# Feed-forward residual: x goes through TensorE's accumulation instead of VectorE's add

## The chip, the cores and the metric

The kernel runs on one core of a Trainium2 chip, as one program. Its time is the device time of one execution in microseconds (us). A core has TensorE (PE in the profile; its weight loads are PEld), VectorE (DVE), ScalarE (ACT), GpSimd (POOL) and the queues that issue transfers (SP). The engines run each their own stream of instructions and wait for each other on semaphores.

## The reference

A layer of a hybrid model on x of 4096 rows and 256 channels, all in float32:

```
x = x + time_mix(layernorm(x))
x = x + ffn(layernorm(x))
x = x + gated_recurrence(layernorm(x))
x = x + ffn(layernorm(x))
```

The feed-forward step stands in it twice, with the same weights. `Q` is a blockwise FP4 quantise and dequantise in blocks of 16:

```
gate, y = Q(h) @ Q(w_gate).T, Q(h) @ Q(w_up).T      # 256 -> 704, h = layernorm(x)
return Q(silu(gate) * y) @ Q(w_down).T              # 704 -> 256
```

The change touches only how its result is added to x.

## The kernel before, in words

Five stages stand one behind the other, each a block that all engines leave together: the time mix (with its result in HBM), the quantising of the feed-forward weights, the first feed-forward step (FFN1), the recurrence, and the second (FFN2). From FFN1 on, x stands in SBUF as `X`, 32 tiles of 128 rows by 256 channels. `build_ffn` walks it in 16 pairs of tiles (j = 0 to 15). Nothing schedules the instructions: each engine's order is written out by hand, with loops for the middle pairs, and `Steps` turns a named step of pair j into the semaphore value to wait for.

For pair j, by engine and line:

- DVE `norm(j)` (L1315 to L1323) takes mean and variance, POOL makes the scale, ACT `norm(j)` (L1395) writes the normalised `xn`.
- DVE `pre(j)` quantises `xn` into `xq` (lines 1145 to 1167 of `Quantiser.emit`). PE `pre(j)` transposes it into `pxT` (L1447), ACT copies that to `xqT` (L1400).
- PE `gate_up(j, t)` (L1458, 8 matmuls, 16 records of 352 columns) makes gate and up of tile t in the PSUM tensor `gu`. ACT takes the silu (L1404), DVE `gated(j, t)` multiplies it with up into `hh` (L1339). `gu` is single: the next `gate_up` waits for that multiply.
- DVE `post(j)` quantises `hh` into `hq`. PE `post(j)` transposes `hq` into `phT` (L1472), ACT copies that into `hqT` (L1412, L1416), and PE multiplies it with the down weights `WD` into `pdn` (L1481), 6 matmuls for each of the two tiles. Five of the six have 128 rows of contraction, the last has 64.
- DVE `result(j)` adds `pdn` to the pair's part of `X` (L1354). In FFN2 the SP queue stores that part to HBM (L1296) when the add is done.

The streams are shifted against each other. PE's loop over j holds `gate_up(j, 1)`, `post(j - 1)`, `pre(j + 1)`, `gate_up(j + 1, 0)`. DVE's holds `gated(j, 0)`, `pre(j + 1)`, `norm(j + 2)`, `gated(j, 1)`, `post(j)`, `result(j - 1)`. ACT's holds `silu(j, 1)`, `post(j - 1)`, `norm(j + 2)`, `pre(j + 1)`, `silu(j + 1, 0)`.

Of the kernel before, what the change touches and what calls it, by code (L numbers as in the profile page):

```python
# [9 lines left out]
ALU = mybir.AluOpType  # L10
ACT = mybir.ActivationFunctionType
# [1232 lines left out]
def build_ffn(nc, name, X, WG, WD, ID, x_loaded=None, store=None):  # L1244


    with ExitStack() as ctx:
# [3 lines left out]
        def sem(n):  # L1251
            return ctx.enter_context(nc.semaphore(f"{name}_{n}"))

        PAIR, PAIRS, FH = 2, TILES // 2, FF // 2
# [5 lines left out]
        hqT = sb("hqT", [P, PAIR, len(FK), P])  # L1260
# [5 lines left out]
        pdn = ctx.enter_context(nc.psum_tensor(f"{name}_pdn", [P, PAIR, C], F32))  # L1266
# [12 lines left out]
        vpost = Steps(sem("post_vector"), quanth.steps())  # L1279
        ppost = Steps(sem("post_tensor"), [f"hT{t}{n}" for t in pair for n in range(2)] + ["down"])  # L1280
        apost = Steps(sem("post_scalar"), [f"hT{t}{n}" for t in pair for n in range(2)])
        vout = Steps(sem("results"), ["out"])
        setup = sem("setup")
        stored = sem("stored")

        def tiles(j):
            return X[:, bass.ds(j * (PAIR * C), PAIR * C)].rearrange("p (n c) -> p n c", c=C)

        with nc.Block() as block:
            @block.sync  # L1290
            def _(e):
                if store is not None:
                    dst = store.rearrange("(n p) c -> p n c", p=P)
                    with e.Fori(0, PAIRS) as j:
                        e.wait_ge(vout.sem, vout.at(j, "out"))
                        e.dma_start(dst[:, bass.ds(j * PAIR, PAIR), :], tiles(j)).then_inc(stored, 16)  # L1296
                    e.wait_ge(stored, 16 * PAIRS)

# [8 lines left out]
            @block.vector  # L1307
            def _(e):
                def norm(j, first=False):

                    if not first:

                        e.wait_ge(anorm.sem, anorm.at(j - 1, "xn1"))
                    for t in pair:
                        vnorm.done(e.bn_stats(bn[:, t, :], tiles(j)[:, t, :]), f"bn{t}")  # L1315

                    e.wait_ge(vnorm.sem, vnorm.at(j, "bn1"))
                    vnorm.done(e.memset(veps[:, :], 0.0), "vz")
                    for t in pair:
                        vnorm.done(e.bn_aggr(mv[:, t, :], bn[:, t, :]), f"mv{t}")  # L1320
                    e.wait_ge(vnorm.sem, vnorm.at(j, "mv1"))
                    vnorm.done(e.tensor_scalar(veps[:, :], mv[:, :, 1], LN_EPS, None, ALU.add), "veps")
                    vnorm.done(e.tensor_scalar(nmean[:, :], mv[:, :, 0], -1.0, None, ALU.mult), "nmean")  # L1323

                def pre(j, first=False):

                    e.wait_ge(anorm.sem, anorm.at(j, "xn1"))

                    def free():

                        e.wait_ge(ppre.sem, ppre.at(j - 1, "xT"))

                    quant.emit(e, vpre, j, xn[:, :], xq[:, :], free=None if first else free)

                def gated(j, t):

                    e.wait_ge(ptile[t].sem, ptile[t].at(j, "up"))
                    e.wait_ge(atile[t].sem, atile[t].at(j, "silu"))
                    vtile[t].done(e.tensor_tensor(hh[:, t * FF:t * FF + FF].rearrange("p (n f) -> p n f", f=FH),  # L1339
                                                  sg[:, :].rearrange("p (n f) -> p n f", f=FH),  # L1340
                                                  gu[:, 2:4, 0:FH], ALU.mult), "h")

                def post(j, first=False):
                    e.wait_ge(vtile[1].sem, vtile[1].at(j, "h"))

                    def free():

                        e.wait_ge(ppost.sem, ppost.at(j - 1, "hT11"))

                    quanth.emit(e, vpost, j, hh[:, :], hq[:, :], free=None if first else free)  # L1350

                def result(j):
                    e.wait_ge(ppost.sem, ppost.at(j, "down"))
                    vout.done(e.tensor_tensor(tiles(j), tiles(j), pdn[:, :, :], ALU.add), "out")  # L1354

                e.memset(mhalf[:, :], -0.5).then_inc(setup, 1)
                e.wait_ge(setup, 1)
                if x_loaded is not None:
                    e.wait_ge(x_loaded, 16 * LOADS)

                norm(0, True)
                pre(0, True)
                norm(1)
                gated(0, 0)
                pre(1)
                norm(2)
                gated(0, 1)
                post(0, True)
                with e.Fori(1, PAIRS - 2) as j:
                    gated(j, 0)  # L1370
                    pre(j + 1)
                    norm(j + 2)
                    gated(j, 1)
                    post(j)
                    result(j - 1)
                gated(PAIRS - 2, 0)
                pre(PAIRS - 1)
                gated(PAIRS - 2, 1)
                post(PAIRS - 2)
                result(PAIRS - 3)  # L1380
                gated(PAIRS - 1, 0)
                gated(PAIRS - 1, 1)
                post(PAIRS - 1)
                result(PAIRS - 2)
                result(PAIRS - 1)

            @block.scalar
            def _(e):
                def norm(j, first=False):
                    e.wait_ge(pool.sem, pool.at(j, "shift"))  # L1390
                    if not first:

                        e.wait_ge(vpre.sem, vpre.at(j - 1, "xxn"))
                    for t in pair:
                        anorm.done(e.activation(xn[:, t * C:t * C + C], tiles(j)[:, t, :], ACT.Identity,  # L1395
                                                bias=shift[:, t:t + 1], scale=rstd[:, t:t + 1]), f"xn{t}")

                def pre(j):
                    e.wait_ge(ppre.sem, ppre.at(j, "xT"))
                    apre.done(e.activation(xqT[:, :, :, :], pxT[:, :, :, :], ACT.Copy), "xT")  # L1400

                def silu(j, t):
                    e.wait_ge(ptile[t].sem, ptile[t].at(j, "gate"))
                    atile[t].done(e.activation(sg[:, :].rearrange("p (n f) -> p n f", f=FH), gu[:, 0:2, 0:FH],  # L1404
                                               ACT.Silu), "silu")

                def post(j):
                    for t in pair:
                        for n in range(2):
                            e.wait_ge(ppost.sem, ppost.at(j, f"hT{t}{n}"))  # L1410
                            full = 3 - n
                            ins = e.activation(hqT[:, t, 3 * n:3 * n + full, :], phT[:, n, 0:full * P].rearrange(  # L1412
                                "p (k t) -> p k t", t=P), ACT.Copy)
                            if n:
                                rest = FK[-1][1]
                                ins = e.activation(hqT[0:rest, t, 5, :], phT[0:rest, n, 2 * P:3 * P], ACT.Copy)  # L1416
                            apost.done(ins, f"hT{t}{n}")

                norm(0, True)
                norm(1)  # L1420
                pre(0)
                silu(0, 0)
                silu(0, 1)
                norm(2)
                pre(1)
                silu(1, 0)
                with e.Fori(1, PAIRS - 2) as j:
                    silu(j, 1)
                    post(j - 1)
                    norm(j + 2)  # L1430
                    pre(j + 1)
                    silu(j + 1, 0)
                silu(PAIRS - 2, 1)
                post(PAIRS - 3)
                pre(PAIRS - 1)
                silu(PAIRS - 1, 0)
                silu(PAIRS - 1, 1)
                post(PAIRS - 2)
                post(PAIRS - 1)

            @block.tensor
            def _(e):
# [20 lines left out]
                def post(j, first=False):  # L1463
                    e.wait_ge(vpost.sem, vpost.at(j, "hq"))
                    for t in pair:
                        for n in range(2):
# [3 lines left out]
                            for m in range(3):  # L1470
                                k0, kn = FK[3 * n + m]
# [2 lines left out]
                            ppost.done(ins, f"hT{t}{n}")  # L1474
                    if not first:

                        e.wait_ge(vout.sem, vout.at(j - 1, "out"))
                    for t in pair:
                        e.wait_ge(apost.sem, apost.at(j, f"hT{t}1"))
                        for m, (k0, kn) in enumerate(FK):  # L1480
                            ins = e.matmul(pdn[:, t, :], hqT[0:kn, t, m, :], WD[0:kn, m, :], start=m == 0,  # L1481
                                           stop=m == len(FK) - 1)
                    ppost.done(ins, "down")

# [331 lines left out]
```

## Time and profile before

| | |
|---|---|
| median of 3 runs | 2428.28 us (2425.74 to 2437.92) |
| the profiled execution | 2434.83 us, span 2433.0 us |
| TensorE's mean granted clock | 0.763 of full speed |
| busy, share of the span | PE 72%, PEld 50%, DVE 72%, ACT 33%, POOL 7% |
| FFN1, from its first DVE instruction to its last | about 1542 to 1894 us |
| FFN2, the same | about 2080 to 2430 us |

The span is the time between the first and the last recorded instruction. The busy shares are means over all five stages. PE's busy time counts pipelined matmuls whose ends are modelled, so the starts of its rows are safer to subtract than their ends. "x16" behind a row counts records, and a float32 matmul makes two of them, a transpose one.

### The profile page before, as it was taken

What the parts mean: (1) busy time and instruction counts of PE and PEld (TensorE: products, weight loads), DVE (VectorE), ACT (ScalarE), POOL (GpSimd) and SP (SyncE); (2) the same over time, 40 slices, a digit from 0 to 9 for tenths busy, and PEclk for the clock granted to TensorE, in tenths of its full rate; (3) what the DMA queues carried; (4) which work ended last, traced back from release to release, by engine and by line L of the source; (5) the groups of instructions that cost most, each with busy time, mean ns of one, the idle gap of its engine ahead of it and who ended that gap; (6) DMA issues with size and microseconds to landing.
All of it is one profiled execution on the core that took longest, in us unless ns stands there. A gap on an engine that the chain in (4) does not pass through costs nothing. (4 is left out here: it accounts for less than half of the span.)

```text
span 2433.0 us, 62300 instructions
## 1 busy us (share of the span) xinstructions
PE 1747.3 (72%) x25378; PEld 1222.0 (50%) x25378; DVE 1759.6 (72%) x3602; ACT 800.9 (33%) x1488; POOL 173.0 (7%) x212
## 2 busy tenths in 40 slices
PE   3766766766676676676676743488888688588887
PEld 2544544544554454454454532355555566355555
DVE  3756866766866766766765864799998466699996
ACT  3324424424324423424324320222222466222221
POOL 0100110110010010010010000000000122000000
PEclk8766675675675675675775665699999899799999
DMA  1000000000000000000000003000000000000000
GB/s 59 6 16 2 15 15 2 15 15 3 15 15 3 15 15 3 15 15 3 15 15 3 11 11 111 0 0 0 0 0 0 18 0 0 1 13 13 13 13 18
DMA packets 22653, 30.55 MB, mean 13 GB/s; under 512 B 1184, under 2 KB 21792, under 8 KB 22048
## 3 DMA queue, kind: packets, MB, share of 16 engines
q1 hardware_dynamic: 22432, 27.02, 3.4%
q8 instruction: 210, 3.44, 0.6%
q14 instruction: 11, 0.09, 0.0%
HBM read 18.63 MB, written 8.39 MB: 11 GB/s over the span
## 5 line engine op out<-in xcount | busy, mean ns | idle before, releaser
L1458 PE MATMUL ffn_gu<-WG,ffn_xqT 128*128 128x352 f32 x1024 | 331.6, 478 | 73.5 <-DVE ffn_hh L1339 42.3
L1458 PEld LDWEIGHTS ffn_gu<-WG,ffn_xqT 128*128 128x128 f32 x1024 | 195.3, 196 | 199.8 <-DVE ffn_hh L1339 60.3
L530 DVE TENSOR_TENSOR tm_Xp<-tm_Xp,tm_tmp 128x30 f32<-128x30 f32 (+14 forms) x480 | 205.6, 428 | 16.5
L1481 PE MATMUL ffn_pdn<-WD,ffn_hqT 128*128 128x256 f32 (+1 forms) x768 | 191.2, 394 | 0.0
L530 DVE TENSOR_TENSOR tm_tmp<-tm_Mp,tm_Xp 128x30 f32<-128x30 f32 (+14 forms) x480 | 158.0, 329 | 12.3
L849 PE MATMUL mixps<-tm_SS,tm_AT 32*32 32x32 f32 x2048 | 61.5, 234 | 138.8 <-DVE tm_SS L530 57.0
L1481 PEld LDWEIGHTS ffn_pdn<-WD,ffn_hqT 128*128 128x128 f32 (+1 forms) x768 | 136.5, 191 | 45.5 <-issue 31.8
L849 PE MATMUL mixps<-tm_xm,tm_mix_weights 128*128 128x256 f32 (+1 forms) x576 | 139.4, 388 | 8.8 <-POOL tm_xm L325 7.9
L849 PE MATMUL mixps<-tm_AQm,tm_BK 64*32 64x256 f32 x2048 | 135.3, 601 | 13.5 <-ACT tm_AQm L668 13.5
L1404 ACT ACTIVATE ffn_sg<-ffn_gu 128x704 f32<-128x704 f32 x64 | 48.5, 757 | 273.9 <-PE ffn_gu L1458 273.9
L530 DVE TENSOR_TENSOR tm_SS<-mixps,tm_Hs 128x64 f32<-128x64 f32 x128 | 28.7, 224 | 145.6 <-PE mixps L849 144.9
L849 PE MATMUL mixps<-tm_MBh,tm_ZN 32*32 32x96 f32 x4096 | 115.0, 359 | 20.5 <-issue 20.5
L849 PEld LDWEIGHTS mixps<-tm_SS,tm_AT 32*32 32x32 f32 x2048 | 44.9, 137 | 165.6 <-issue 164.5
L849 PEld LDWEIGHTS mixps<-tm_xm,tm_mix_weights 128*128 128x128 f32 (+1 forms) x576 | 101.4, 184 | 43.4 <-POOL tm_xm L325 24.3
L849 PE MATMUL mixps<-tm_R,tm_Mp 32*32 32x32 f32 x4096 | 65.5, 239 | 63.4 <-DVE tm_Mp L566 42.2
L1689 PE MATMUL recps<-rec_xrT,rec_weights 128*128 128x256 f32 x384 | 96.8, 413 | 16.0 <-ACT rec_xrT L1642 16.0
L668 ACT ACTIVATE tm_AQm<-tm_AQ,tm_mix_consts 128x512 f32<-128x512 f32 x128 | 81.9, 711 | 64.1 <-DVE tm_AQ L363 64.0
L366 DVE SCALAR_TENSOR_TENSOR tm_xm<-mixps,tm_mix_weights,tm_xx 128x256 f32<-128x256 f32 x128 | 55.5, 473 | 65.6 <-PE mixps L849 65.5
L849 PEld LDWEIGHTS mixps<-tm_R,tm_Mp 32*32 32x32 f32 x4096 | 62.5, 145 | 75.2 <-issue 75.2
L849 PEld LDWEIGHTS mixps<-tm_AQm,tm_BK 64*32 64x32 f32 x2048 | 58.7, 160 | 77.8 <-issue 74.9
L849 PE MATMUL mixps<-tm_MKh,tm_VN 32*32 32x96 f32 x2048 | 71.0, 359 | 36.6 <-issue 36.6
L1689 PEld LDWEIGHTS recps<-rec_xrT,rec_weights 128*128 128x128 f32 x384 | 78.7, 209 | 31.7 <-issue 16.2
(234 smaller groups left out, 3510.3 us busy)
## 6 DMA issues: line engine op xcount, KB each, us to landing
tm_xres<-x SPq DMA_DIRECT2D x16, 256.0 KB, 2.7
tm_xin<-x SPq DMA_DIRECT2D x16, 256.0 KB, 3.1
after_time_mix<-tm_xres SPq DMA_DIRECT2D x16, 256.0 KB, 2.1
X<-after_time_mix SPq DMA_DIRECT2D x4, 1024.0 KB, 12.1
out<-X SPq DMA_DIRECT2D x16, 256.0 KB, 2.1
tm_mix_weights<-mix SPq DMA_DIRECT2D x1, 2380.0 KB, 8.5
w_gu_raw<-wgu SPq DMA_DIRECT2D x1, 1408.0 KB, 6.3
rec_weights<-rec SPq DMA_DIRECT2D x1, 1026.0 KB, 4.9
```

Source lines behind the costliest of these rows:

```text
L366: fvec.done(e.scalar_tensor_tensor(out=out, in0=a, scalar=s, in1=b, op0=op0, op1=op1), name)
L530: vec.done(e.tensor_tensor(out, a, b, op), name)
L668: fact.done(e.activation(out, a, func, bias=bias, scale=scale), name)
L849: return e.matmul(out, lhsT, rhs, start=start, stop=stop, **more)
L1404: atile[t].done(e.activation(sg[:, :].rearrange("p (n f) -> p n f", f=FH), gu[:, 0:2, 0:FH], ACT.Silu), "silu")
L1458: ins = e.matmul(gu[:, chunk, 0:FH], xqT[:, t, h, :], WG[:, h, chunk, :], start=h == 0, stop=h == HF - 1)
L1481: ins = e.matmul(pdn[:, t, :], hqT[0:kn, t, m, :], WD[0:kn, m, :], start=m == 0, stop=m == len(FK) - 1)
L1689: ins = e.matmul(ps[1 + n][:, h, :], w_in[:, kc, n * C + h * P:n * C + h * P + P], xrT[:, kc, :], start=kc == 0, stop=kc == HF - 1)
```

## The change

The add on DVE goes (`result` in the vector block). PE's `post(j)` now opens each tile's accumulation in `pdn` with one more matmul, whose weights are the identity `ID` (128x128) and whose moving operand is the tile of `X` (128x256). The six matmuls with `WD` follow with `start=False`. A `result` on ACT copies `pdn` into `X`, by one activation a pair. The semaphore `results` is now counted by ACT. PE and SP wait for it in the same places as before, but PE's wait now stands ahead of the first identity matmul.

```
-        vout = Steps(sem("results"), ["out"])
+        aout = Steps(sem("results"), ["out"])
...
-                def result(j):
-                    e.wait_ge(ppost.sem, ppost.at(j, "down"))
-                    vout.done(e.tensor_tensor(tiles(j), tiles(j), pdn[:, :, :], ALU.add), "out")
...
+                def result(j):
+                    e.wait_ge(ppost.sem, ppost.at(j, "down"))
+                    aout.done(e.activation(tiles(j), pdn[:, :, :], ACT.Copy), "out")
...
                     norm(j + 2)
                     pre(j + 1)
                     silu(j + 1, 0)
+                    result(j - 1)
                 silu(PAIRS - 2, 1)
                 post(PAIRS - 3)
                 pre(PAIRS - 1)
                 silu(PAIRS - 1, 0)
+                result(PAIRS - 3)
                 silu(PAIRS - 1, 1)
                 post(PAIRS - 2)
+                result(PAIRS - 2)
                 post(PAIRS - 1)
+                result(PAIRS - 1)
...
-                        e.wait_ge(vout.sem, vout.at(j - 1, "out"))
+                        e.wait_ge(aout.sem, aout.at(j - 1, "out"))
                     for t in pair:
+                        e.matmul(pdn[:, t, :], ID[:, :], tiles(j)[:, t, :], start=True, stop=False)
                         e.wait_ge(apost.sem, apost.at(j, f"hT{t}1"))
                         for m, (k0, kn) in enumerate(FK):
-                            ins = e.matmul(pdn[:, t, :], hqT[0:kn, t, m, :], WD[0:kn, m, :], start=m == 0,
+                            ins = e.matmul(pdn[:, t, :], hqT[0:kn, t, m, :], WD[0:kn, m, :], start=False,
                                            stop=m == len(FK) - 1)
```

On PE, in the loop of `build_ffn`, from the last transposes of `phT` to the transposes of the next pair, the order before:

```order
L1472 MATMUL ffn_phT<-ID,ffn_hq 64x128
L1481 MATMUL ffn_pdn<-WD,ffn_hqT 128x256 [waits ffn1_post_scalar,ffn1_results]
L1481 MATMUL ffn_pdn<-WD,ffn_hqT 128x256 x5
L1479 REGISTER_ALU
L1481 MATMUL ffn_pdn<-WD,ffn_hqT 128x256 [waits ffn1_post_scalar]
L1444 ISA
L1447 MATMUL ffn_pxT<-ID,ffn_xq 128x128 [waits ffn1_pre_vector]
```

The same place in the changed kernel:

```order
L1472 MATMUL ffn_phT<-ID,ffn_hq 64x128
L1479 ISA [waits ffn1_results]
L1479 MATMUL ffn_pdn<-X,ID 128x256
L1482 MATMUL ffn_pdn<-WD,ffn_hqT 128x256 [waits ffn1_post_scalar]
L1482 MATMUL ffn_pdn<-WD,ffn_hqT 128x256 x5
L1479 ISA
L1480 REGISTER_ALU
L1444 ISA
L1447 MATMUL ffn_pxT<-ID,ffn_xq 128x128 [waits ffn1_pre_vector]
```

Each tile's group of six matmuls has a seventh in front of it (the second group's rows read like the first's and are not repeated), and the address of the tile in `X` is worked out by a sequencer instruction ahead of it.

On ACT, at the end of the same loop (`ffn_sg` is the silu's output), the order before:

```order
L1400 ACTIVATE ffn_xqT<-ffn_pxT 128x512 [waits ffn1_pre_tensor]
L1403 ISA
L1404 ACTIVATE ffn_sg<-ffn_gu 128x704 [waits ffn1_first_tensor]
L1427 REGISTER_ALU
L1427 COMPARE_AND_BRANCH
L1404 ACTIVATE ffn_sg<-ffn_gu 128x704 [waits ffn1_second_tensor]
```

And in the changed kernel:

```order
L1392 ACTIVATE ffn_xqT<-ffn_pxT 128x512 [waits ffn1_pre_tensor]
L1395 ISA
L1396 ACTIVATE ffn_sg<-ffn_gu 128x704 [waits ffn1_first_tensor]
L1412 REGISTER_ALU
L1413 ISA [waits ffn1_post_tensor]
L1413 ACTIVATE X<-ffn_pdn 128x512
L1423 REGISTER_ALU
L1423 COMPARE_AND_BRANCH
```

The copy stands behind the silu of tile 0 of pair j + 1 and ahead of everything of the next turn.

## Rows read from the trace of the kernel before

**Rows 1.** The page's part 1: busy time, share of span, instructions

```profile
PE 1747.3 (72%) x25378; PEld 1222.0 (50%) x25378; DVE 1759.6 (72%) x3602; ACT 800.9 (33%) x1488; POOL 173.0 (7%) x212
```

**Rows 2.** Windows: length, busy PE, PEld, DVE, ACT, POOL, clock, DMA share, GB/s

```profile
1604.15:1845.75 241.60, 215.81 (x864) 142.06 (x864) 231.44 (x361) 61.00 (x132) 10.61 (x24) 1.00 0.00 0
2140.32:2381.93 241.61, 215.81 (x864) 142.07 (x864) 231.45 (x361) 61.02 (x132) 10.60 (x24) 1.00 0.04 13
```

**Rows 3.** Timeline of DVE, end of one turn of FFN2's loop: start, us, instruction

```profile
2218.72 1.63 DVE L1167 TENSOR_TENSOR ffn_hq<-ffn_hq,ffn_h_scale 128x1408 f32<-128x1408 f32 x1
2220.27 0.68 DVE L1354 TENSOR_TENSOR X<-X,ffn_pdn 128x512 f32 x1
2220.86 0.88 DVE L1339 TENSOR_TENSOR ffn_hh<-ffn_sg,ffn_gu 128x704 f32<-128x704 f32 x1
```

**Rows 4.** Timeline of PE, the same turn; in brackets idle before, and releaser

```profile
2201.66 5.00 PE L1458 MATMUL ffn_gu<-WG,ffn_xqT 128*128 128x352 f32 x16 [1.21 <-DVE ffn_hh L1339]
2206.50 0.82 PE L1472 MATMUL ffn_phT<-ID,ffn_hq 128*128 128x128 f32 x6
2207.57 0.97 PE L1472 MATMUL ffn_phT<-ID,ffn_hq 128*128 128x128 f32 x6 [0.25 <-ACT ffn_hqT L1412]
2208.38 5.93 PE L1481 MATMUL ffn_pdn<-WD,ffn_hqT 128*128 128x256 f32 x24
2215.59 5.00 PE L1458 MATMUL ffn_gu<-WG,ffn_xqT 128*128 128x352 f32 x16 [0.69 <-ACT ffn_xqT L1400]
2221.80 5.00 PE L1458 MATMUL ffn_gu<-WG,ffn_xqT 128*128 128x352 f32 x16 [1.21 <-DVE ffn_hh L1339]
```

**Rows 5.** Timeline of ACT, the same turn and the start of the next

```profile
2218.26 0.76 ACT L1404 ACTIVATE ffn_sg<-ffn_gu 128x704 f32<-128x704 f32 x1 [2.72 <-PE ffn_gu L1458]
2224.47 0.76 ACT L1404 ACTIVATE ffn_sg<-ffn_gu 128x704 f32<-128x704 f32 x1 [5.46 <-PE ffn_gu L1458]
```

**Rows 6.** Timeline of PE and DVE, FFN1, around the first loop turn

```profile
1589.93 0.82 PE L1472 MATMUL ffn_phT<-ID,ffn_hq 128*128 128x128 f32 x6
...
1604.15 0.89 DVE L1339 TENSOR_TENSOR ffn_hh<-ffn_sg,ffn_gu 128x704 f32<-128x704 f32 x1 [1.04 <-PE ffn_gu L1458]
1605.09 5.00 PE L1458 MATMUL ffn_gu<-WG,ffn_xqT 128*128 128x352 f32 x16 [1.07 <-DVE ffn_hh L1339]
1609.93 0.82 PE L1472 MATMUL ffn_phT<-ID,ffn_hq 128*128 128x128 f32 x6
```

**Rows 7.** Lines L1481, L1354, L1400 alone: ns min/median/max, first and last start

```profile
L1481 PE MATMUL ffn_pdn<-WD,ffn_hqT x768: 376/379/635, 1591.8 to 2429.1; 128*128 128x256 f32 x192
L1354 DVE TENSOR_TENSOR X<-X,ffn_pdn x32: 679/680/690, 1602.4 to 2429.6; 128x512 f32 x26, 128x512 f32<-128x512 f32 x6
L1400 ACT ACTIVATE ffn_xqT<-ffn_pxT x32: 573/597/599, 1554.8 to 2396.1; 128x512 f32<-128x512 f32 x32
```

**Rows 8.** Timeline of PE, recurrence: float32 matmuls of 256 columns

```profile
1971.14 5.44 PE L1689 MATMUL recps<-rec_xrT,rec_weights 128*128 128x256 f32 x24 [1.01 <-ACT rec_xrT L1642]
1976.42 1.89 PE L1700 MATMUL recps<-rec_weights,rec_hT 128*128 128x256 f32 x8
```

**Rows 9.** Timeline of PEld (weight loads), FFN2: one tile's group in `pdn`

```profile
2208.27 2.03 PEld L1481 LDWEIGHTS ffn_pdn<-WD,ffn_hqT 128*128 128x128 f32 x10
2210.63 0.29 PEld L1481 LDWEIGHTS ffn_pdn<-WD,ffn_hqT 64*128 64x128 f32 x2 [0.33 <-issue]
2211.26 2.02 PEld L1481 LDWEIGHTS ffn_pdn<-WD,ffn_hqT 128*128 128x128 f32 x10 [0.33 <-issue]
```

**Rows 10.** Timeline of PE and DVE, the last three pairs of FFN2

```profile
2387.70 0.82 PE L1472 MATMUL ffn_phT<-ID,ffn_hq 128*128 128x128 f32 x6
2407.61 0.82 PE L1472 MATMUL ffn_phT<-ID,ffn_hq 128*128 128x128 f32 x6
2420.12 3.08 PE L1472 MATMUL ffn_phT<-ID,ffn_hq 128*128 128x128 f32 x12 [4.70 <-DVE ffn_hq L1167]
2429.56 0.69 DVE L1354 TENSOR_TENSOR X<-X,ffn_pdn 128x512 f32<-128x512 f32 x1 [8.89 <-PE ffn_pdn L1481]
```

More of the change, by code:

```diff
@@ L1281, in build_ffn @@
         apost = Steps(sem("post_scalar"), [f"hT{t}{n}" for t in pair for n in range(2)])
-        vout = Steps(sem("results"), ["out"])
+        aout = Steps(sem("results"), ["out"])
         setup = sem("setup")
@@ L1294, in _ @@
                     with e.Fori(0, PAIRS) as j:
-                        e.wait_ge(vout.sem, vout.at(j, "out"))
+                        e.wait_ge(aout.sem, aout.at(j, "out"))
                         e.dma_start(dst[:, bass.ds(j * PAIR, PAIR), :], tiles(j)).then_inc(stored, 16)
@@ L1350, in post @@
                     quanth.emit(e, vpost, j, hh[:, :], hq[:, :], free=None if first else free)
-                def result(j):
-                    e.wait_ge(ppost.sem, ppost.at(j, "down"))
-                    vout.done(e.tensor_tensor(tiles(j), tiles(j), pdn[:, :, :], ALU.add), "out")
                 e.memset(mhalf[:, :], -0.5).then_inc(setup, 1)
@@ L1374, in _ @@
                     post(j)
-                    result(j - 1)
                 gated(PAIRS - 2, 0)
@@ L1379, in _ @@
                 post(PAIRS - 2)
-                result(PAIRS - 3)
                 gated(PAIRS - 1, 0)
@@ L1383, in _ @@
                 post(PAIRS - 1)
-                result(PAIRS - 2)
-                result(PAIRS - 1)
             @block.scalar
@@ L1417, in post, with result @@
                             apost.done(ins, f"hT{t}{n}")
+                def result(j):
+                    e.wait_ge(ppost.sem, ppost.at(j, "down"))
+                    aout.done(e.activation(tiles(j), pdn[:, :, :], ACT.Copy), "out")
                 norm(0, True)
@@ L1432, in _ @@
                     silu(j + 1, 0)
+                    result(j - 1)
                 silu(PAIRS - 2, 1)
@@ L1436, in _ @@
                 silu(PAIRS - 1, 0)
+                result(PAIRS - 3)
                 silu(PAIRS - 1, 1)
                 post(PAIRS - 2)
+                result(PAIRS - 2)
                 post(PAIRS - 1)
+                result(PAIRS - 1)
             @block.tensor
@@ L1475, in post @@
                     if not first:
-                        e.wait_ge(vout.sem, vout.at(j - 1, "out"))
+                        e.wait_ge(aout.sem, aout.at(j - 1, "out"))
                     for t in pair:
+                        e.matmul(pdn[:, t, :], ID[:, :], tiles(j)[:, t, :], start=True, stop=False)
                         e.wait_ge(apost.sem, apost.at(j, f"hT{t}1"))
                         for m, (k0, kn) in enumerate(FK):
-                            ins = e.matmul(pdn[:, t, :], hqT[0:kn, t, m, :], WD[0:kn, m, :], start=m == 0,
+                            ins = e.matmul(pdn[:, t, :], hqT[0:kn, t, m, :], WD[0:kn, m, :], start=False,
                                            stop=m == len(FK) - 1)
```

## The prediction

> **What bounds the kernel now.** The page's totals come first, and they mislead: DVE and PE are both busy for 72% of the span [rows 1], but these are means over five stages of which the change touches two. So I cut out the stretch of each feed-forward step in which the loop runs evenly, twelve pairs long [rows 2]. There PE's clock is 1.00, a pair takes 241.6 / 12 = 20.13 us, DVE is busy for 231.4 / 241.6 = 96% of it and PE for 89%. DVE is the bound by that view: the add of L1354 starts while the multiply behind the quantiser still ends, and the next multiply L1339 follows without a wait [rows 3].
>
> The share does not say how far behind PE is, and the change adds work there. PE's timeline of one pair [rows 4] has 2.15 us of idle: 1.21 for DVE's multiply, 0.25 for ACT's copy of the first transposes, 0.69 for ACT's copy of `xqT`. All three are steps of a ring: `gate_up(j, 1)`, transposes, down projection, transposes of `xq`, copy, `gate_up(j + 1, 0)`, DVE's multiply, and round again. PE could use only that part of the 1.21 us in which DVE is late. The `gate_up` that starts at 2215.59 ends at 2220.59, and DVE's multiply starts at 2220.86, so it stands at most 0.27 us behind [rows 3, 4].
>
> How much of that is real shows at the loop's first turn, where DVE was early: it waited 1.04 us for PE's `gate_up` before the multiply at 1604.15, and PE idled 1.07 us and not 1.21 [rows 6]. In that turn PE sets the pace. From one pair's first transposes to the next's it took 1609.93 - 1589.93 = 20.00 us. So PE's ring needs 20.00 us, DVE's 20.13, and **the slack of PE is 0.13 us a pair**. Both engines are at the bound.
>
> **What is removed.** The add on DVE is 0.68 us [rows 7], but DVE's rows overlap a little: from its start to the next start is 2220.86 - 2220.27 = 0.59 us [rows 3]. DVE's pair falls to 20.13 - 0.59 = 19.54 us. As PE's ring is 20.00, at most 0.13 us a pair of this can be had, even if all the rest were free.
>
> **What is added on PE.** Two matmuls a pair, with float32 operands of 128 rows and 256 columns, as the ones with `WD`. The 32 pairs have 12 of those each, 384 in all, and the trace has 768 records [rows 7], so each is two passes; the identity matmuls bring four passes a pair. A pass is priced by the distance of starts. In the recurrence 24 passes of this shape, all with 128 rows, run in 5.44 us with a last one of 0.38 us [rows 7, 8], which gives (5.44 - 0.38) / 23 = 0.220; the eight behind them give (1.89 - 0.38) / 7 = 0.216. In `pdn` itself a group of 12 passes goes from 2208.27 to 2211.26, 2.99 us or 0.249 a pass, but that holds the two gaps of 0.33 us around the 64-row matmul [rows 9], and the change adds no such matmul. I take 0.217. Four passes are **0.87 us**, with 0.85 to 1.00 (4 x 0.249) as the near bounds.
>
> Are they hidden? They stand behind the last transposes of `hq` and ahead of the groups with `WD`. PE has no idle time there now: transposes and `pdn` follow without one [rows 4]. The wait for ACT's copy, ahead of which each identity matmul could run, is met when PE comes to it. The wait for `results` ahead of the first has been met for long, since ACT's copy lies nearly 9 us ahead of it (below). A wait that is already met costs nothing visible: between the two lines of the recurrence one stands, and the starts are 0.22 us apart [rows 8]. So the 0.87 us goes into the ring whole.
>
> The row shows 0.217 us for a pass of 256 columns [rows 8]. The Trainium skill's page "TensorE: Matmul & The Clock Gate" (Back-to-back issue gap) states 262 cycles for 256 columns on the fast clock, which is 0.109 us. By it the two matmuls would cost 4 x 0.109 = 0.44 us, an estimate, and the kernel would end near 2438 us; the trace disagrees for these float32 passes, and I go by the row.
>
> **What is added on ACT.** One copy of 128x512 from PSUM. The same shape is L1400, 0.60 us [rows 7]. It comes behind the silu at 2218.26, that is from about 2219.0 to 2219.7, and the next silu starts at 2224.47 after 5.46 us of idle [rows 5]. Its `pdn` has been ready since 2208.38 + 5.93 = 2214.3 [rows 4]. It costs nothing, and would only do so if it ended over 4 us later. At the end of each step one copy is on the path, where the add was.
>
> **The sum, for one feed-forward step.** I count from the first transposes of `hq` of pair 0; nothing ahead of them changes.
> - Pair 0 to 1 is set by PE already [rows 6]: +0.87.
> - Pairs 1 to 13, twelve distances of 20.13: PE needs 20.00 + 0.87 = 20.87, DVE 19.54. Each grows by 0.74: +8.88.
> - Pair 13 to 14 took 2407.61 - 2387.70 = 19.91 [rows 10], less than PE's 20.00, so PE set it too: +0.87.
> - Pair 14 to 15 hangs on DVE's quantising after the last `gate_up`, and PE idles 4.70 us ahead of it [rows 10], which swallows the identity matmuls of pair 14: 0.
> - Behind the last transposes the whole down projection is on the path, then the last add, which waited 8.89 us [rows 10]: +0.87, and 0.60 for 0.68: -0.08.
>
> That is 11.41 us, and 22.8 us for both steps. With a price c for the two matmuls it is 2 x (15c - 1.64): fifteen places where c is paid, less 12 x 0.13 of slack and the 0.08. The profiled execution took 2434.83 us, its span 2433.0; it would become 2457.6. The median of the runs shown is 6.5 us lower, 2428.28, and the same sum on it gives **2451.1 us**, 0.94% slower. A measurement of this kernel tells about 0.5%, 12 us, from no change.
>
> **Rivals.**
> 1. *The identity matmuls are hidden (not slower).* Place: PE between the transposes of `hq` and the groups with `WD`, and the wait for ACT's copy there. If PE really stood still there, as the 0.25 us ahead of the second transposes shows it can, the matmuls would fill that time. With c = 0 the sum is 2 x (-1.64) = -3.3 us, 2425.0. The loss passes 12.1 us from c = 0.51 on; below that it is no change. Against it: no idle time in front of `pdn` [rows 4]. 5 in 100.
> 2. *The identity matmul is cheap (within 0.5%).* A transpose through the same `ID` makes one record, six for six [rows 4], not two. If a product with the identity did as well, or if a pass took half as long, c = 2 x 0.217 = 0.43 and the sum is 2 x (6.45 - 1.64) = +9.7 us: 2438. Against it: it is issued as an ordinary matmul. 8 in 100. The gap of 262 cycles in the Trainium skill, named above, gives the same sum.
> 3. *Each one breaks the stream.* The switch to and from the 64-row matmul costs 2.99 - 12 x 0.217 = 0.39 us a group [rows 9]. If the new weights, the address worked out ahead of them and the wait behind them cost as much once a pair, c = 1.26 and the loss is 34.5 us: 2463. If they do so at both tiles, c = 1.65: 2474. For it: the address must be ready in PE's sequencer first. Against: waits already met cost nothing in the recurrence. 9 in 100.
> 4. *Something ends faster than by 0.5%.* PE's ring would have to fall by over 0.4 us a pair, and nothing in the change shortens it. 2 in 100.
>
> **How the numbers follow.** The forecast has 76 in 100; its own range, c from 0.85 to 1.00, is 2450.5 to 2455. The range goes down to the second rival, 2437, and up to the nearer form of the third, 2463; what lies outside is the first rival, the double form of the third, and the last. Faster 0.02; same 0.14 (the first two rivals, and a forecast that falls short); slower 0.84.
>
> **What would show it.** In the loop DVE's multiply L1339 of tile 0 should wait about 1.3 us for PE in each pair, where it waits for nothing now. Twelve pairs should take about 250.5 us and not 241.6, with DVE busy for about 89% and PE for 90%. `pdn` should show 28 records a pair, and last 6.8 us where it lasts 5.93 [rows 4]. ACT should have a copy of 0.6 us that nothing waits for, but at each step's end. I am wrong if the pair stays at 20.1 us, if `pdn` shows 26 records, or if a gap stands between an identity matmul and the first with `WD`.

## The result, and the profile after

| | before | changed |
|---|---|---|
| median | 2429.5 us (9 runs) | 2453.91 us (9 runs) |
| lowest to highest | 2423.21 to 2445.24 | 2447.59 to 2468.8 |
| profiled execution | 2434.83 us, span 2433.0 | 2453.91 us, span 2452.1 |

The ratio is 1.009, with a 95% interval from 1.0064 to 1.0116. The change makes the kernel slower by 0.9%. Here and below the ratio is estimated from all runs of a comparison. It is not the quotient of the two medians, from which it differs by up to 0.4%.

The windows over the same twelve pairs of each step, whose rows before are [rows 2] (length, busy PE, PEld, DVE, ACT, POOL, clock, DMA share, GB/s):

```profile
1600.58:1850.76 250.18, 226.16 (x912) 151.17 (x912) 225.35 (x348) 66.85 (x144) 10.60 (x24) 1.00 0.00 0
2149.31:2399.49 250.18, 226.16 (x912) 151.17 (x912) 225.36 (x348) 66.85 (x144) 10.60 (x24) 1.00 0.04 13
```

Twelve pairs take 250.18 us where they took 241.6, so a pair has grown from 20.13 to 20.85 us. DVE's share has fallen from 96% to 90%, PE's has risen from 89% to 90%. The shares are equal now and name no bound; the waits do. The timeline of DVE at the end of a turn, against [rows 3]:

```profile
2229.88 1.63 DVE L1167 TENSOR_TENSOR ffn_hq<-ffn_hq,ffn_h_scale 128x1408 f32<-128x1408 f32 x1
2232.74 0.89 DVE L1339 TENSOR_TENSOR ffn_hh<-ffn_sg,ffn_gu 128x704 f32<-128x704 f32 x1 [1.23 <-PE ffn_gu L1458]
```

The add is gone, and in its place DVE waits 1.23 us for `gate_up`. It waited for nothing there before. The timeline of PE for one turn, against [rows 4]:

```profile
2212.82 5.00 PE L1458 MATMUL ffn_gu<-WG,ffn_xqT 128*128 128x352 f32 x16 [1.07 <-DVE ffn_hh L1339]
2217.66 0.82 PE L1472 MATMUL ffn_phT<-ID,ffn_hq 128*128 128x128 f32 x6
2218.73 0.97 PE L1472 MATMUL ffn_phT<-ID,ffn_hq 128*128 128x128 f32 x6 [0.25 <-ACT ffn_hqT L1404]
2219.54 0.60 PE L1479 MATMUL ffn_pdn<-X,ID 128*128 x2
2219.97 2.95 PE L1482 MATMUL ffn_pdn<-WD,ffn_hqT 128*128 128x256 f32 x12
2222.85 0.70 PE L1479 MATMUL ffn_pdn<-X,ID 128*128 x2
2223.39 2.95 PE L1482 MATMUL ffn_pdn<-WD,ffn_hqT 128*128 128x256 f32 x12
2226.26 0.66 PE L1447 MATMUL ffn_pxT<-ID,ffn_xq 128*128 128x128 f32 x4
2227.61 5.00 PE L1458 MATMUL ffn_gu<-WG,ffn_xqT 128*128 128x352 f32 x16 [0.69 <-ACT ffn_xqT L1392]
2233.68 5.00 PE L1458 MATMUL ffn_gu<-WG,ffn_xqT 128*128 128x352 f32 x16 [1.07 <-DVE ffn_hh L1339]
```

From one pair's first transposes to the start of `pxT` nothing waits but the 0.25 us for ACT's copy, as before. The two identity matmuls (L1479) are two records each and stand between the transposes and the groups with `WD` without a gap. `pdn` as a whole lasts from 2219.54 to 2223.39 + 2.95 = 2226.34, 6.80 us, where it lasted 5.93. The idle time ahead of `gate_up` of tile 1 is 1.07 us, the value of [rows 6], in which PE set the pace. ACT in the same turn, against [rows 5]:

```profile
2209.42 0.76 ACT L1396 ACTIVATE ffn_sg<-ffn_gu 128x704 f32<-128x704 f32 x1 [2.72 <-PE ffn_gu L1458]
2210.08 0.59 ACT L1413 ACTIVATE X<-ffn_pdn 128x512 f32 x1
2215.49 0.76 ACT L1396 ACTIVATE ffn_sg<-ffn_gu 128x704 f32<-128x704 f32 x1 [4.83 <-PE ffn_gu L1458]
```

ACT's copy of 0.59 us starts as soon as the silu allows, and 4.83 us of idle time follow it. The lines that touch `pdn`, alone (ns min/median/max, first and last start), against [rows 7]:

```profile
L1482 PE MATMUL ffn_pdn<-WD,ffn_hqT x768: 376/379/634, 1587.8 to 2448.4; 128*128 128x256 f32 x192
L1479 PE MATMUL ffn_pdn<-X,ID x128: 379/382/635, 1587.4 to 2445.6; 128*128 x104, 128*128 128x256 f32 x24
L1413 ACT ACTIVATE X<-ffn_pdn x32: 592/592/597, 1598.8 to 2448.8; 128x512 f32 x26, 128x512 f32<-128x512 f32 x6
```

There are 128 records with the identity, 28 a pair with the others. The ends of FFN2, against [rows 10]:

```profile
2405.28 0.82 PE L1472 MATMUL ffn_phT<-ID,ffn_hq 128*128 128x128 f32 x6
2426.04 0.82 PE L1472 MATMUL ffn_phT<-ID,ffn_hq 128*128 128x128 f32 x6
2438.56 0.87 PE L1472 MATMUL ffn_phT<-ID,ffn_hq 128*128 128x128 f32 x6 [3.84 <-DVE ffn_hq L1167]
2448.77 0.60 ACT L1413 ACTIVATE X<-ffn_pdn 128x512 f32<-128x512 f32 x1 [6.97 <-PE ffn_pdn L1482]
```

Laid out by the terms of the sum, from the first transposes of `hq` to the end of the last write of `X` (starts of rows like those above; all in us):

| stretch | before, FFN1 / FFN2 | changed, FFN1 / FFN2 | forecast growth |
|---|---|---|---|
| pair 0 to 1 | 20.00 / 20.00 | 20.85 / 20.85 | 0.87 |
| pairs 1 to 13 | 241.59 / 241.60 | 250.18 / 250.19 | 8.88 |
| pair 13 to 14 | 19.91 / 19.91 | 20.77 / 20.76 | 0.87 |
| pair 14 to 15 | 12.51 / 12.51 | 12.52 / 12.52 | 0 |
| last transposes to the end | 10.27 / 10.13 | 10.59 / 10.81 | 0.79 |
| sum | 304.28 / 304.15 | 314.91 / 315.13 | 11.41 |

The steps grew by 10.63 and 10.98 us, 21.6 together. The two profiled executions differ by 19.1 us, since other stages, which the change doesn't touch, differ by a few us from run to run: FFN1's first transposes came at 1589.93 us before and at 1585.51 after. The table is therefore the sharper measure, and the experiments are read by it too: "the steps" below are its two sums, FFN1 and FFN2, and "the pair" is a twelfth of its second row.

### The profile page after: what moved, and what is told of

The parts are those of the page before. It is cut to its first block and busy times, and to the rows that moved or that the text cites. A ratio compares the mean times of both kernels' runs of the same rounds, so it can differ in the third digit from the quotient of the medians.

```text
span 2452.1 us, 62578 instructions
## 1 busy us (share of the span) xinstructions
PE 1763.8 (72%) x25506; PEld 1247.2 (51%) x25506; DVE 1741.7 (71%) x3570; ACT 817.7 (33%) x1520; POOL 172.9 (7%) x212
## 5 line engine op out<-in xcount | busy, mean ns | idle before, releaser
L849 PE MATMUL mixps<-tm_AQm,tm_BK 64*32 64x256 f32 x2048 | 124.3, 570 | 13.5 <-ACT tm_AQm L668 13.5
L1339 DVE TENSOR_TENSOR ffn_hh<-ffn_sg,ffn_gu 128x704 f32<-128x704 f32 x64 | 56.6, 884 | 69.9 <-PE ffn_gu L1458 69.9
```

The lines of the kernel that those rows point to most:

```text
L849: return e.matmul(out, lhsT, rhs, start=start, stop=stop, **more)
```

## The experiments

The theory: PE and DVE each have a ring of work per pair, 20.00 and 20.13 us before. The change takes 0.59 us from DVE's ring, which leaves PE's as the bound, and puts 0.86 us into PE's. The rivals: the handover to ACT costs the time; the break in PE's stream costs it and not the passes; DVE alone is the bound, as its share says. Medians are compared within one comparison only, in which both kernels ran on the same chip; the median of the kernel before was 2427.78 to 2441.82 us in them, and a pair's length in the trace is far steadier.

**The result back on DVE.** The identity matmuls stay, and DVE copies the sum.

```
-                    vout.done(e.tensor_tensor(tiles(j), tiles(j), pdn[:, :, :], ALU.add), "out")
+                    vout.done(e.tensor_copy(tiles(j), pdn[:, :, :]), "out")
...
+                        e.matmul(pdn[:, t, :], ID[:, :], tiles(j)[:, t, :], start=True, stop=False)
```

> The identity matmuls stay on TensorE, but VectorE and not ScalarE brings the sum back, with a copy where its add was. Theory (TensorE's ring was 0.13 us a pair short of being the bound, and four passes of 0.213 us go into it whole): VectorE's pair is about 20.1 us, still below TensorE's 20.85, so the loop's pair stays at 20.85 us and the loss is that of the changed kernel, about +22 us against before. Rival (the loss comes from the handover to ScalarE): with the result back on VectorE the pair falls to about 20.1 us and the kernel to within 3 us of before.

Measured: median 2461.78 us against 2438.24 of the kernel before in the same comparison, ratio 1.0133 (1.0093 to 1.0172). The pair is 20.85 us in both steps, to 0.01 us that of the changed kernel, and the steps take 315.07 and 315.14 us. DVE's wait is 0.63 us in place of 1.23. So ACT's copy has no part in the loss: giving DVE its 0.6 us back only shortens its wait.

**No identity matmul.** The changed kernel without them; x isn't added.

```
-                        e.matmul(pdn[:, t, :], ID[:, :], tiles(j)[:, t, :], start=True, stop=False)
```

> The changed kernel without the identity matmuls, so ScalarE writes the down projection alone into X and the residual is left out of the computation. Theory: TensorE's ring is 20.00 us again and VectorE's 19.54, so the pair is 20.00 us with a short wait of VectorE for gate_up, and both steps together are 3 us shorter than before (ratio 0.999): all that taking the add from VectorE can give is this. Rival (ScalarE's copy holds TensorE up): the pair stays above 20.13 us. Rival (VectorE alone is the bound, as its busy share says): the pair falls to 19.54 us and the kernel by 16 us or more.

Measured: median 2434.91 against 2438.24, ratio 0.9995 (0.9964 to 1.0026). The pair is 19.986 us, the steps 303.17 us each, about 1 us shorter than before. Together that is 2.1 us and not the 3 expected; the last stretch of each step was longer than before, 10.92 us, at a lower granted clock (0.73 against 0.79 and 0.80). The multiply of tile 0 on DVE:

```profile
2254.87 0.89 DVE L1339 TENSOR_TENSOR ffn_hh<-ffn_sg,ffn_gu 128x704 f32<-128x704 f32 x1 [0.37 <-PE ffn_gu L1458]
2274.86 0.89 DVE L1339 TENSOR_TENSOR ffn_hh<-ffn_sg,ffn_gu 128x704 f32<-128x704 f32 x1 [0.37 <-PE ffn_gu L1458]
```

DVE waits 0.37 us, and 19.99 us lie between the two starts. That is the whole worth of freeing DVE in this order of work: 20.133 - 19.986 = 0.147 us a pair. Whoever takes DVE for the only bound, as its share of 96% suggests, counts on the whole 0.59 us, four times as much.

**Each identity matmul twice.** The first is closed at once and overwritten by the second.

```
+                        e.matmul(pdn[:, t, :], ID[:, :], tiles(j)[:, t, :], start=True, stop=True)
                         e.matmul(pdn[:, t, :], ID[:, :], tiles(j)[:, t, :], start=True, stop=False)
```

> Each identity matmul is issued twice; the second one opens the accumulation anew, so the output is the same. Theory (the price is passes of 0.213 us that stand in the ring): another 0.85 us a pair, pair 21.70 us, about +25 us against the changed kernel and +47 us against before. Rival (the price is the break in the stream, a switch of weights, address and wait once a tile): the second one costs well under 0.85 us a pair, and the loop's pair stays below 21.3 us.

Measured: median 2478.94 against 2438.24, ratio 1.0193 (1.0162 to 1.0224). The pair is 21.712 us, 0.863 more than in the changed kernel. The first identity matmuls cost the same: 20.849 us with them, 19.986 in the run without. PE's timeline:

```profile
2276.92 0.60 PE L1479 MATMUL ffn_pdn<-X,ID 128*128 x2
2277.35 0.59 PE L1480 MATMUL ffn_pdn<-X,ID 128*128 x2
2277.78 2.95 PE L1483 MATMUL ffn_pdn<-WD,ffn_hqT 128*128 128x256 f32 x12
```

The starts are 0.43 us apart, two passes of 0.215. The second identity matmul costs what the first did, so the price is that of its passes and there is no extra one for the break.

**The identity matmul in PE's wait.** One matmul of 512 columns for both tiles, in place of the two in `post`, ahead of `gate_up` of tile 1.

```
+                def seed(j, first=False):
+                    if not first:
+                        e.wait_ge(aout.sem, aout.at(j - 1, "out"))
+                    e.matmul(pdn[:, :, :], ID[:, :], tiles(j), start=True, stop=False)
...
                 with e.Fori(2, PAIRS - 1) as j:
+                    seed(j - 1)
                     gate_up(j, 1)
```

> One identity matmul of 512 columns for both tiles of a pair is issued ahead of gate_up of tile 1, where TensorE waits 1.07 us for VectorE's multiply; ScalarE's copy of the pair before is done by then. Theory: 0.85 us fit into 1.07, so the ring is 20.00 us again, the pair is 20.00 us, and both steps together are about 3 us shorter than before (ratio 0.999), with no identity matmul on the path at the step's end either. Rival (the wait can't be filled, since the next gate_up's weights or the semaphore are held behind the identity matmul): pair 20.4 us or more and a loss of over 8 us against before.

Measured: median 2431.85 against 2438.24, ratio 0.9998 (0.997 to 1.0026). The pair is 19.986 us, to 0.001 that without any identity matmul:

```profile
2273.53 5.00 PE L1458 MATMUL ffn_gu<-WG,ffn_xqT 128*128 128x352 f32 x16 [0.69 <-ACT ffn_xqT L1392]
2278.37 1.02 PE L1466 MATMUL ffn_pdn<-X,ID 128*128 x2
2279.60 2.63 PE L1458 MATMUL ffn_gu<-WG,ffn_xqT 128*128 128x352 f32 x8 [0.21 <-DVE ffn_hh L1339]
```

The identity matmul (L1466) runs straight behind `gate_up`, and the idle time ahead of the next is 0.21 us where it was 1.07. The same arithmetic costs 0.86 us a pair in one place and nothing in the other. The kernel is then no slower than before, and no faster that the medians could tell: PE's ring is still 19.99 us, and the steps are 303.0 and 303.2 us, 2.2 less than before together.

**Both rings shortened.** On top of the edit above, the transposes of the next pair's `xq` move between the two tiles' groups of `pdn`, so that ACT's copy to `xqT` runs beside the second group.

```
                         for m, (k0, kn) in enumerate(FK):
                             ins = e.matmul(pdn[:, t, :], hqT[0:kn, t, m, :], WD[0:kn, m, :], start=False,
...
+                        if t == 0 and between is not None:
+                            pre(between, False)
                     ppost.done(ins, "down")
+                    if between is not None:
+                        e.wait_ge(apre.sem, apre.at(between, "xT"))
```

> The run before with the identity matmul in TensorE's wait for VectorE, and one thing more: the transposes of the next pair's xq stand between the two tiles' groups of pdn, so that ScalarE's copy to xqT (0.69 us of TensorE's idle time in each pair) runs beside the second group. Theory (two rings, TensorE 19.99 us and VectorE 19.54 without the add): TensorE's ring falls to 19.30 and VectorE's decides, the pair is 19.54 us, each step is about 8 us shorter and the kernel 16 us faster than before (ratio 0.993). Rival (VectorE's busy share was never a bound without the add, or a third ring through ScalarE takes over): the pair stays at 19.99 us and the ratio at 0.999.

Measured: median 2421.53 against 2441.82, ratio 0.9932 (0.9909 to 0.9955). The pair is 19.526 us, the steps 294.35 and 294.37 us, 20 us less than before together. PE and, below, DVE:

```profile
2260.09 2.95 PE L1484 MATMUL ffn_pdn<-WD,ffn_hqT 128*128 128x256 f32 x12
2262.97 0.66 PE L1447 MATMUL ffn_pxT<-ID,ffn_xq 128*128 128x128 f32 x4
2263.46 2.95 PE L1484 MATMUL ffn_pdn<-WD,ffn_hqT 128*128 128x256 f32 x12
2266.34 5.00 PE L1459 MATMUL ffn_gu<-WG,ffn_xqT 128*128 128x352 f32 x16
2271.18 1.02 PE L1467 MATMUL ffn_pdn<-X,ID 128*128 x2
2272.89 2.34 PE L1459 MATMUL ffn_gu<-WG,ffn_xqT 128*128 128x352 f32 x7 [0.69 <-DVE ffn_hh L1339]
```

```profile
2270.41 1.62 DVE L1167 TENSOR_TENSOR ffn_hq<-ffn_hq,ffn_h_scale 128x1408 f32<-128x1408 f32 x1
2271.96 0.88 DVE L1339 TENSOR_TENSOR ffn_hh<-ffn_sg,ffn_gu 128x704 f32<-128x704 f32 x1
```

`gate_up` of tile 0 follows the second group without a wait, and DVE's multiply starts 1.55 us behind the start of the quantiser's last instruction, with no wait for PE. DVE is the bound at last, and with it 0.6 us a pair of freed DVE time shows in the result. This is the version that beats both kernels clearly. PE's ring had been expected at 19.30 us; pair 0 to 1, which PE sets, took 19.04 (the reason stands two runs below).

**The transposes moved in the kernel before.** The same edit on the kernel before, with the add on DVE and no identity matmul:

```
-                    post(j - 1)
-                    pre(j + 1)
+                    post(j - 1, False, j + 1)
                     gate_up(j + 1, 0)
```

> The kernel before with nothing but the transposes of xq between the two groups of pdn; the add stays on VectorE. Theory: TensorE's ring falls by 0.69 us to 19.30, VectorE's stays at 20.13 and decides, so the loop's pair stays at 20.13 us and the kernel gains 1 to 3 us, from the pairs at both ends of each step only. Rival (TensorE's ring alone decides, and freeing VectorE gives nothing): the pair falls below 19.6 us and the kernel gains 14 us or more without the change.

Measured: median 2443.28 against 2441.82, ratio 1.0015 (0.9995 to 1.0036). PE's ring did shorten: pair 0 to 1 takes 19.05 us where it took 20.00. But the loop's pair did not stay at 20.13; it averages 20.42 us in FFN1 and 20.38 in FFN2. Two `gate_up`s of tile 1 of that run, and the windows of the pairs they are in:

```profile
2206.50 6.70 PE L1459 MATMUL ffn_gu<-WG,ffn_xqT 128*128 128x352 f32 x16 [2.16 <-DVE ffn_hh L1339]
2227.24 5.00 PE L1459 MATMUL ffn_gu<-WG,ffn_xqT 128*128 128x352 f32 x16 [1.07 <-DVE ffn_hh L1339]
```

```profile
2205.57:2226.30 20.73, 19.41 (x72) 12.65 (x72) 19.47 (x32) 4.98 (x11) 0.89 (x2) 0.92 0.04 13
2226.30:2246.44 20.14, 17.72 (x72) 11.81 (x72) 19.29 (x31) 5.08 (x11) 0.89 (x2) 1.00 0.04 13
```

Behind 2.16 us of idle time the same 16 records take 6.70 us, behind 1.07 us they take 5.00. PE's granted clock, which stands at 1.2 or 2.4 GHz, is 0.92 of full speed on average in the pair of the one and 1.00 in that of the other. The two kinds alternate through the loop, up to the last two such waits of FFN2, behind which `gate_up` took 5.00 us. Of the 1.7 us lost in a long `gate_up`, 0.6 reach DVE: its pair is 20.73 us there and not 20.13. The loss goes with the one long wait and not with the idle time as a whole: before, PE idled 2.15 us in every pair, in three pieces, and the clock was 1.00; here it idles less on average, 2.41 and 1.32 us by turns (each with 0.25 us ahead of the second transposes). Neither of my two expectations had this, and the kernel did not gain the 1 to 3 us.

**The transposes moved in the changed kernel.** The same edit, with the identity matmuls where the change puts them.

> The changed kernel, its identity matmuls where the change puts them, with the transposes of xq between the two groups of pdn. Theory: the ring is 20.85 - 0.69 = 20.16 us, still above VectorE's 19.54, so the pair is 20.16 us and the kernel within 3 us of before: a saving of 0.69 us in the ring pays for most of the identity matmuls' 0.85. Rival (the copy's 0.69 us is not in the ring): the pair stays at 20.85 us.

Measured: median 2438.61 against 2441.82, ratio 0.9978 (0.9953 to 1.0004). The pair is 19.893 us, not 20.16, and so 0.24 us below that of the kernel before: the move saves 0.96 us and not the 0.69 of the copy. In the run with both edits above, `pdn` from its first start at 2260.09 to the next `gate_up` at 2266.34 takes 6.25 us. Before, it was 2215.59 - 2208.38 = 7.21 [rows 4]. Two parts make it up. From the start of the transposes of `xq` to what follows them are 0.49 us (2262.97 to 2263.46), and were 1.35 in the changed kernel (2226.26 to 2227.61), 0.86 less: with ACT's copy, the transposes' own last part has left the ring. The other 0.10 us lies between the two groups of `pdn`. The second group started 2.99 us behind the first [rows 9], and the transposes that now stand there start 2.88 us behind it.

**Both rings shortened, with the result on DVE.** ACT's `result` goes, and DVE's stands where it stood before:

```
+                    aout.done(e.tensor_copy(tiles(j), pdn[:, :, :]), "out")
```

> The run with both edits, but VectorE brings the sum back by a copy where its add was, and not ScalarE. Theory: VectorE's ring is 20.13 us again, so the pair is 20.13 us and nothing is gained against before (at each step's end the last identity matmul also waits for VectorE's copy of the pair before, about 1.5 us); the difference to the run with ScalarE's copy, about 0.59 us a pair, is what taking the result from VectorE is worth once TensorE's ring is out of the way. Rival (ScalarE's copy was worth nothing in any arrangement): the pair is the same as with ScalarE's copy.

Measured: median 2437.11 against 2441.82, ratio 0.9992 (0.9966 to 1.0018). The pair is 20.136 us, 0.61 more than with ACT's copy, and nothing is gained. Pair 14 to 15 takes 14.98 us and not 12.51, because the last identity matmul waits there for DVE's copy; 2.47 us, where about 1.5 were expected.

**A filler in the wait.** The kernel before with the transposes moved, plus one matmul whose product is overwritten.

```
+                def filler(j):
+                    e.wait_ge(vout.sem, vout.at(j - 1, "out"))
+                    e.matmul(pdn[:, :, :], ID[:, :], tiles(j), start=True, stop=True)
...
                 with e.Fori(2, PAIRS - 1) as j:
+                    filler(j - 1)
                     gate_up(j, 1)
```

> The kernel before with the transposes between the two groups, where every second pair took 20.7 us behind a gate_up of 6.69 us, and one matmul more that computes nothing that is used: in TensorE's wait for VectorE's multiply it multiplies X with the identity into pdn, which the next group overwrites. Theory (the 2.15 us of idle time in that wait let TensorE's clock fall to half in the gate_up behind it): the filler parts the idle time, every gate_up takes 5.00 us at clock 1.00, and the pair is 20.13 us. Rival (the longer gate_up comes from the order of the instructions, not from the idle time): some gate_ups still take 6.69 us and the mean pair stays at 20.4 us.

Measured: median 2424.86 against 2427.78, ratio 0.9977 (0.9957 to 0.9997). The pair is 20.134 us in both steps, and every `gate_up` is short:

```profile
2204.31 5.00 PE L1459 MATMUL ffn_gu<-WG,ffn_xqT 128*128 128x352 f32 x16
2210.61 1.12 PE L1466 MATMUL ffn_pdn<-X,ID 128*128 x2 [1.30 <-DVE X L1354]
2211.56 4.90 PE L1459 MATMUL ffn_gu<-WG,ffn_xqT 128*128 128x352 f32 x16
```

The filler (L1466) parts the idle time into 1.30 us and almost nothing. A matmul that computes nothing of use makes the twelve pairs 3 us shorter than in the run without it.

**No identity matmul, transposes moved.** The run without identity matmuls, with the edit of `post` and `pre`; x isn't added.

> The run without the identity matmuls (the residual is left out of the computation), with the transposes between the two groups. Theory of two rings: TensorE's is 19.05 us, VectorE's 19.53, so the pair is 19.53 us and the kernel about 16 to 18 us faster than before, as with the identity matmul in the wait: hidden, the identity matmul costs nothing. TensorE's idle time ahead of gate_up of tile 1 is then about 1.5 us and unbroken; if that is enough for its clock to fall as behind 2.15 us, some gate_ups take 6.7 us and the pair comes out above 19.6 us.

Measured: median 2421.19 against 2427.78, ratio 0.9959 (0.9938 to 0.9981). The pair is 19.529 us and the steps 294.51 and 294.43 us, to 0.2 us those of the version with both rings shortened, which has the identity matmul in the wait. One `gate_up` of tile 1:

```profile
2197.05 5.00 PE L1459 MATMUL ffn_gu<-WG,ffn_xqT 128*128 128x352 f32 x16 [1.56 <-DVE ffn_hh L1339]
```

1.56 us of idle time did not cost the clock. Hidden in the wait, the identity matmul costs nothing.

## Why the prediction was right

- **PE's slack of 0.13 us a pair** was read from one turn in which DVE waited. The run without identity matmuls gives 0.147. This number decided the sign: by DVE's share alone the change was a gain of 0.59 us a pair.
- **The price of the identity matmuls**, 0.87 us a pair, was 0.863 in the loop (20.849 against 19.986) and 0.863 again for the second ones. A pass is 0.216 us and not 0.217; the recurrence was the right row to take it from, and the 0.249 of the `pdn` group rightly an upper bound. The gap of 0.109 us a pass, by which the kernel would have ended near 2438 us, is ruled out for these float32 passes.
- **All of it in the ring**: shown, since the same arithmetic costs nothing when it is issued in the wait ahead of `gate_up` of tile 1. The first rival, that it is hidden where the change puts it, fell; the second, one pass instead of two, fell by the 128 records; the third, a break in the stream, by the doubled run.
- **ACT's copy costs nothing**: shown by the run in which DVE copies, and by its 4.83 us of idle time behind it.
- **DVE's ring without the add**, 19.54 us, is 19.53 where DVE is the bound.
- **Pair 14 to 15 hides pair 14's identity matmuls**: 12.51 and 12.52 us.
- **The step's end** was mis-sized. I had 0.79 us; it grew by 0.32 and 0.68. The term had the work right and left out PE's clock, which stands at half speed for part of this stretch, behind idle time of 4.70 us before and 3.84 changed. Windows from the last transposes of `hq` to the end of the step, FFN1 and FFN2, before and changed (the clock is the third figure from the end):

```profile
1883.94:1894.20 10.26, 9.54 (x36) 6.92 (x36) 1.23 (x2) 2.06 (x6) 0.00 (x0) 0.79 0.01 2
2420.12:2430.25 10.13, 9.40 (x36) 6.81 (x36) 1.23 (x2) 2.06 (x6) 0.00 (x0) 0.80 0.08 26
```

```profile
1889.83:1900.43 10.60, 9.95 (x40) 7.36 (x40) 0.00 (x0) 2.65 (x7) 0.00 (x0) 0.84 0.00 0
2438.56:2449.37 10.81, 9.92 (x40) 7.45 (x40) 0.00 (x0) 2.54 (x7) 0.00 (x0) 0.84 0.00 0
```

With half of the time at half speed taken off, the stretch is 8.08 and 8.09 us before and 8.88 and 9.10 changed, a growth of 0.80 and 1.01. The clock gave back 0.47 and 0.33 of it; the 0.2 us by which FFN2 lies above the 0.79 stay unexplained. The same subtraction fits the other runs: in the eight kernels that have no identity matmul in this stretch it lasts 9.53 to 11.23 us, and without the lost time 7.98 to 8.09. Why the clock comes back sooner in one step than in another, these rows do not show, so no such term could be forecast closer than the spread of 1.7 us, and I had put no bound on it.

The sum, 22.8 us, stands against 21.6 in the steps and 24.4 between the medians. Of the 1.2 us between the sum and the steps, half is the loop, 8.59 us a step for the forecast 8.88 (a price of 0.863 and a slack of 0.147), and half the step's ends. That the ends came no further off is luck, since in other runs their length moves by more than the whole term. Two small slips of the working bear on nothing: 2 x (6.45 - 1.64) is 9.6 and not 9.7, and the range goes down to 2437 where the second rival gives 2438.

## What to carry to other kernels

A busy share near 100% names an engine, not how much can be won by freeing it: look for a place in the trace where that engine waits for the other one, and read the other's ring there. Work that moves to the second engine is free or costs its whole duration depending on whether it is issued in that engine's wait or in its stream. Here the move lost with PE's ring at 20.85 us against the 20.13 of DVE before. It paid a little once PE's ring, with the new work in it, was below 20.13 (19.99 with the identity matmuls in the wait, 19.89 with the transposes moved), and in full only when DVE's own shortened ring of 19.53 was the longer of the two.

## What the runs showed of the hardware

PE's clock fell behind idle time of 2.15 us, in every second pair of the loop in the kernel before with the transposes moved: a `gate_up` that takes 5.00 us took 6.70, with a granted clock of 0.92 over the pair. Behind 1.07 and 1.56 us it stayed at 1.00 through the loops of both steps. It did not fall each time even behind 2.15 us: in FFN2 the last two such waits of the loop left `gate_up` at 5.00 us. A matmul in the middle of the wait kept it up. The kernel before shows the same loss outside its loop: ahead of FFN1's, `gate_up` takes 6.69 us behind idle times of 3.21 and 3.62 us. The Trainium skill's page "TensorE: Matmul & The Clock Gate" (Why this matters for your kernels) advises to leave TensorE no long idle gaps between bursts of matmuls. The trace agrees, and shows that in such a loop 2.15 us can be long enough, with 1.7 us lost in the burst behind it.

I had also not expected that taking idle time out of PE's ring could make a DVE-bound loop slower: the time that the shorter ring saved became one long wait instead of two shorter ones, 0.69 and 1.21 us, and the clock went with it.
